# 120 steps of the outgoing weights in 111 turns instead of 120

**Profile.** How to read it: one execution, slowest core, us unless ns; L and a number is a source line. 1 busy time by engine, 2 the same in 40 slices (tenths; PEclk the granted TensorE clock), 3 DMA queues, 4 the chain that set the end, 5 groups by cost and what they waited for, 6 DMA issues and landing times.

```text
span 6477.3 us, 85825 instructions
## 1 busy us (share of the span) xinstructions
PE 4826.4 (75%) x23849; PEld 3399.0 (52%) x23850; DVE 4652.8 (72%) x5954; ACT 2238.4 (35%) x4540; POOL 3342.7 (52%) x3070
## 2 busy tenths in 40 slices
PE   7825999995888933477774777767778999965558
PEld 4414888874776733233332666656666555851213
DVE  9795776445877879899997888888885000259897
ACT  5623443433555333355552222222205000134334
POOL 0077777777777177789992777777730000000000
PEclk9999999997999955699996887788788999958777
DMA  9994444436889299852243666666641444036674
GB/s 228 258 233 102 140 139 137 140 131 233 289 299 313 94 327 330 272 163 77 70 116 111 217 216 218 219 215 218 216 102 52 149 153 151 30 93 198 182 210 134
DMA packets 719180, 1161.35 MB, mean 179 GB/s; under 512 B 270553, under 2 KB 486082, under 8 KB 704933
## 3 DMA queue, kind: packets, MB, share of 16 engines
q1 hardware_dynamic: 357339, 558.87, 31.2%
q0 software_dynamic: 128608, 306.51, 15.1%
q10 hardware_dynamic: 232938, 292.36, 13.0%
HBM read 672.47 MB, written 484.93 MB: 179 GB/s over the span
## 4 chain that ended last, share of the span: by engine, by line
DVE 31%; PE 29%; POOL 17%; issue 11%; DMA 7%; ACTq 2%; ACT 2%; SPq 1%; DVEq 0%; POOLq 0%
POOL slots_by_block_pair L939 13%; PE psall L1679 8%; PE psall L1531 8%; DVE arena L2233 7%; DVE arena L2242 6%; DVE arena L2207 6%; DMA arena<-table_x,arena 5%; PE psall L1612 4%; DVE arena L2296 3%; POOL arena L981 3%; DVE arena L2439 3%; DMA arena<-counts 1%; ACTq L1127 1%; POOL idle L941 1%; PE psall L1395 1%
## 5 line engine op out<-in xcount | busy, mean ns | idle before, releaser
L970 POOL DMA_INDIRECT slots_by_src<-arena,pos_s x806 | 1322.5, 1641 | 256.9 <-issue 227.4
L981 POOL DMA_INDIRECT arena<-table_x,arena x856 | 955.9, 1117 | 410.3 <-issue 238.2
L939 POOL DMA_INDIRECT slots_by_block_pair<-arena x806 | 828.7, 1028 | 582.8 <-DVE arena L1993 315.1
L1589 PE MATMUL psall<-arena 128*65 128x312 f32 (+3 forms) x3000 | 896.4, 435 | 261.4 <-DVE arena L2242 261.3
L1612 PE MATMUL psall<-arena 128*125 128x256 f32 x1712 | 574.6, 508 | 351.7 <-DVE arena L2296 351.7
L1138 ACT ACTIVATE arena<-psall 128x250 f32<-128x250 f32 (+2 forms) x1002 | 327.4, 368 | 1450.6 <-PE psall L1624 1044.8
L1531 PE MATMUL psall<-arena 128*128 128x250 f32 x2880 | 652.7, 381 | 166.4 <-DVE arena L2187 69.4
L1589 PEld LDWEIGHTS psall<-arena 128*65 128x65 f32 (+1 forms) x3000 | 348.5, 129 | 808.5 <-DVE arena L2242 487.1
L1504 PE MATMUL psall<-shared_w,arena 128*128 128x256 f32 x3264 | 750.3, 383 | 1.7 <-DVE arena L2142 1.7
L1531 PEld LDWEIGHTS psall<-arena 128*128 128x128 f32 x2880 | 537.0, 191 | 282.7 <-issue 222.8
L1612 PEld LDWEIGHTS psall<-arena 128*125 128x125 f32 x1712 | 436.5, 262 | 466.6 <-DVE arena L2296 371.6
(11 more groups left out here) (327 smaller groups left out, 7238.3 us busy)
## 6 DMA issues: line engine op xcount, KB each, us to landing
arena<-counts SPq DMA_DIRECT2D x375, 312.5 KB, 3.4
arena<-slots_by_src SPq DMA_DIRECT2D x107, 1040.0 KB
filters<-arena ACTq DMA_DIRECT2D x204, 520.0 KB, 2.7
arena<-filters POOLq DMA_DIRECT2D x160, 520.0 KB
slots_by_src<-shared_on SPq DMA_DIRECT2D x8, 9230.0 KB, 84.6
weights_out<-arena ACTq DMA_DIRECT2D x125, 320.0 KB, 3.0
counts<-arena ACTq DMA_DIRECT2D x125, 312.5 KB
weights_in<-arena ACTq DMA_DIRECT2D x125, 312.5 KB
```

What stands on the lines that cost most here:

```text
L939: G.indirect_dma_start(slots_c, bass.IndirectOffsetOnAxis(ap=pos_c[:, j, q:q + 1], axis=0), rec_c[:, c, :], None).then_inc(s["scattered_c" ...
L970: G.indirect_dma_start(slots_s, bass.IndirectOffsetOnAxis(ap=pos_s[:, c:c + 1], axis=0), ring_s[:, g % SLOTS, c % TG, :], None).then_inc(r ...
L981: G.indirect_dma_start(hg[:, f % 2, j, :], None, t_x1, bass.IndirectOffsetOnAxis(ap=pay_s[:, f % 2, j, S_IDX:S_IDX + 1].bitcast(I32), axis ...
L1589: last = MM(ps[gat_bank(n, wn, h_, c)][0:F + 1, 0:z - a], rows, g["e1"][:, q % g["RE"], a:z], start=(b == 0), stop=(b == NT - 1))
```

**Timings so far.**

| what | value |
|---|---|
| median of 3 runs | 6485.61 us |
| profiled execution: its time, its span | 6479.1 us, 6477.3 us |
| first to last message product (L2296) | 3555.7 to 4791.5 us |
| stretch 3556 to 4808 us: VectorE busy | 1064.64 of 1252 us |
| the same stretch: GpSimd busy | 940.74 of 1252 us |
| the same stretch: TensorE busy, granted clock | 894.59 of 1252 us, 0.80 |
| stretch 4808 to 4858 us: VectorE busy, TensorE's granted clock | 44.90 of 50 us, 0.97 |

**Computes.**

```python
# layer 1: filtered messages, summed by node
msg = x[col] * filt
agg = jax.ops.segment_sum(msg, row, num_segments=N)
# layer 2: the outgoing half of the aggregation
a_out = jax.ops.segment_sum(feat_out[dst] * ow[:, None], src, num_segments=N)
```

**Patch.** VectorE's loop has 111 turns instead of 120, TensorE's 112 instead of 121. Turn i takes the steps from `i * 120 // 111` up to `(i + 1) * 120 // 111`: one step in 102 turns, two in turns 12, 24, 36, 49, 61, 73, 86, 98 and 110. The second step of a turn stands at its end on VectorE, behind the first one; on TensorE both stand behind the edge sums of the next turn. The buffers and the waits are as before.

```diff
+TURNS = F_STEPS + AHEAD + 1
+
+def weight_turn(i):
+    return range(i * W_STEPS // TURNS, (i + 1) * W_STEPS // TURNS)
...
-            for i in range(max(W_STEPS + 1, F_STEPS + AHEAD)):
+            for i in range(TURNS + 1):
                 if 0 <= i - AHEAD < F_STEPS:
                     edge_sums(i - AHEAD)
-                if 1 <= i <= W_STEPS:
-                    weight_sums(i - 1)
+                for n in weight_turn(i - 1) if i else ():
+                    weight_sums(n)
...
-            for i in range(max(W_STEPS, F_STEPS + AHEAD + 1)):
+            for i in range(TURNS):
                 f = i - AHEAD
                 if 0 <= f < F_STEPS:
                     messages(f)
                 if 0 <= f - 1 < F_STEPS:
                     adds(f - 1)
-                if i < W_STEPS:
-                    weight_onehots(i)
+                now = weight_turn(i)
+                weight_onehots(now[0])
                 if 0 <= f + 1 < F_STEPS:
                     edge_onehots(f + 1)
-                if i < W_STEPS:
-                    weighed(i)
+                weighed(now[0])
+                for n in now[1:]:
+                    weight_onehots(n)
+                    weighed(n)
```

**Forecast.** Gather issue on GpSimd was taken to bound the turns at 11.5 us, VectorE close behind. Some 8 us a double turn, 64 us in all, against 40.3 us saved gave 24 us slower: 6506 us, range 6475 to 6530.

**After the run.** The kernel needs nearly the same time, 0.36% more.

| | kernel before | changed kernel |
|---|---|---|
| median of 8 runs | 6487.22 us (6481.95 to 6495.40) | 6511.87 us (6507.25 to 6514.68) |
| profiled execution: time, span | 6479.1, 6477.3 us | 6496.87, 6495.1 us |
| first to last message product | 1235.7 us | 1298.9 us |
| last message product to the first transposition of the next stage | 68.3 us | 28.3 us |

The ratio is 1.0036, 95% interval 1.0025 to 1.0047: slower by 24.65 us by the medians, 16 to 30 us by the interval. The lower two rows of the table are differences of starts in the two traces. The end behind the messages became 40.0 us shorter, the message turns 63.2 us longer: 23.2 us lost in sum. The two profiled executions differ by 17.8 us; the 5.4 us between lie in stretches that the change doesn't touch.

A forecast was written before the change was run, and what follows sets the result against it.

The forecast's parts named there:

- The end: After the last message turns: eight of the nine weight steps that ran alone go, at 5.04 us each, saving 40.3 us.
- The second step: VectorE in eight inner turns: a second weight step there costs 5.1 us each.
- the wait behind a double turn: VectorE's one-hots wait for a buffer until TensorE's edge sums and first weight step are done: about 7 us more.
- The way to the end: GpSimd: the payload load and the gathers two turns on wait for late messages, leaving some 8 us a double turn.
- The room: Per double turn: 1 us of VectorE slack in each of two turns, 1 us before the gathers, about 1 us on GpSimd.
- the two items of 1 us: Payload load and gathers: 1 us of delay finds room; GpSimd gets about 1 us back by standing still.
- The forecast of the other side: Gathers run ahead, swallowing all but 2 us of each delay: 24 us won, 6462 us; faster by over 0.2% had 0.15.

**Why the prediction was right.**

The prediction added up 24 us of loss and named 6506 us; measured were 24.65 us (16 to 30 us) and 6511.87 us. The two figures of the prediction don't agree: 24 us on the 6485.61 us it started from are about 6510 us, and it gives no reason for the 4 us less. The sum is what came true. The main cause of the loss is that VectorE stood still behind each double turn, 6.7 us a place, until TensorE had freed a one-hot buffer. The terms one by one:

- **The end.** Eight lone weight steps less, at 5.04 us, were to give 40.3 us. From the last message product to the next stage the trace went from 68.3 to 28.3 us: 40.0 us won.
- **The second step** was put at 5.1 us of VectorE in each of eight inner turns. In the double turn shown it took 4.9 us. Alone it is cheap, 2.2 us a place: with TensorE doing the first of the two steps ahead of the next edge sums, so that only the second step's work was left, the message turns grew by 17.7 us in all and the kernel was 20 us (by the medians) to 25 us (by the ratio, 0.9961) faster than before.
- **The main cause: the wait behind a double turn.** With two one-hot buffers, and TensorE doing both steps only behind the next turn's edge sums, VectorE was to stand for 7 us a place, its one-hots starting 11.6 us after the message product instead of 4.5 (4223.74 to 4228.25 in the kernel before). It waited 54.9 us for these matmuls against 1.3 us before, 6.7 us a place; in the one shown it stood 7.16 us and the one-hots started 11.8 us after the product (4419.34 to 4431.10). It is shown from both sides: taking this wait out turned a loss of 24.65 us into a gain of 20 to 25 us, and putting it alone into the kernel before, with no second step anywhere, cost 25 us by the ratio (1.0039, 1.0024 to 1.0053) and 30 us by the medians.
- **The way to the end.** Gather issue on GpSimd was taken as the bound, close to VectorE, and the late messages were to hold up the payload load (the filters and indices of a turn) and with it the gathers two turns on. GpSimd's waits for that load in the inner turns went from 1.1 to 60.9 us, and these 59.8 us are nearly the 63.2 us that the message turns grew; in the place shown the load left when the late product ended and landed 5.1 us later. The gathers also wait for edge sums of two turns earlier; the total put down to that rose by 9.8 us only (35.3 to 45.1 us in the inner turns), and in the place shown the payload could have ended that wait as well.
- **The room.** Of 12 us a double turn, 4 us were to be swallowed: 2 us of VectorE slack, 1 us on the way to the gathers, 1 us that GpSimd wins back. Measured: 4.9 + 6.7 = 11.6 us of work and wait, 63.2 / 8 = 7.9 us paid, so 3.7 us of room. On VectorE all of it shows as less waiting for gathered data, 77.0 us instead of 108.2: 3.9 us a place. The double turn and the one behind it were together 10.2 us longer than before (10 forecast); the next two, at 10.5 and 10.8 us instead of 11.5 and 11.7, won 1.9 us back. On GpSimd the gathers were busy 950.4 us instead of 955.9, 0.7 us a double turn, a part of the same room. No row gave the size of the two items of 1 us, which were called estimates, so that the total fits so closely is in part luck.

The two halves don't add up, and should not: the second step alone cost 2.2 us a place, the wait alone 4.0, both 7.9. VectorE's wait for gathered data fell by 3.2 us a place with the second step alone (108.2 to 82.3 us), by 2.7 with the wait alone (to 86.5 us) and by 3.9 with both: together they found little more room than either alone. These prices rest on one trace each.

The forecast of the other side, that the gathers run far enough ahead to swallow all but 2 us, came true only with the wait taken out: 2.2 us a place, 17.7 us in all, against the 40.0 us won at the end.

**What to carry to other kernels.**

When two items of work go into one turn of a loop over several engines, count the buffers between producer and consumer again: a ring of two that is emptied one turn later, behind work that itself needs the next turn, was just enough for one item a turn and stopped the producer for 7 us with two. Look at the order in the consumer before anything else; here the same spreading, with one of two steps moved ahead on TensorE, went from 25 us lost to 20 to 25 us won. And price a delay in a loop by what is left of it once the room is used up: 4.9 and 6.8 us cost 2.2 and 4.0 us alone, but 7.9 us in neighbouring turns.

**What the runs showed of the hardware.**

Nearly every gather that GpSimd began while VectorE's message product ran ended 0.82 us after the product, at whatever point of it it had begun. In the changed kernel this holds for 100 of 107 such gathers, which took 1.3 to 3.0 us (median 2.3) instead of 0.95; the other seven began within 0.03 us of the product's start and kept 0.95. For example, the product of 4403.18 us ended at 4405.47, and the gather begun beside it at 4406.29, 0.82 us later; with the product of 4419.34 the distance is 0.82 us again.

```profile
4404.12 2.17 POOL L988 DMA_INDIRECT arena<-table_x,arena  x1 [0.30 <-issue]
4406.60 0.94 POOL L988 DMA_INDIRECT arena<-table_x,arena  x1 [0.31 <-issue]
...
4420.36 2.09 POOL L988 DMA_INDIRECT arena<-table_x,arena  x1 [0.30 <-issue]
```

The Trainium skill, "GPSIMD Engine Reference", section "Specifications", says that GpSimd's way to SBUF is shared with VectorE and contended by VectorE instructions with two SBUF inputs. The trace agrees: the product (L2303) reads both inputs from SBUF and stretched the gather, while gathers beside the one-hots, which read one input from PSUM, kept their 0.95 us.

After a delay the message turns ran close to 10.5 us, VectorE's own work, for two turns (means of 10.5 to 10.8 us) before they fell back towards the mean of 11.3 to 11.4 us: the data were there by then, and part of the delay was won back. The last three turns took 14.0 to 17.6 us in every kernel, with VectorE waiting for gathered data; why these gathers land late was not tried.
